# A new entrance for a segmented attention and feed-forward kernel: loads on SyncE's queue in large packets, noises added by GpSimd, projections behind weight halves, four bursts of sines, new early orders

## The chip, the cores and the metric

One Trainium2 chip, 8 NeuronCores, each of which computes one batch element of 4096 rows; nothing is exchanged between them. The metric is the device time of the slowest core in microseconds (us).

## What is computed

```python
# x [8, 4096, 1024]; H 8 heads, DK = DV = 64, segments of L = 256 rows
xn = (x - mean) / sqrt(var + 1e-5)                       # over the 1024 columns
q, k, v = xn @ Wq, xn @ Wk, xn @ Wv                      # [1024, 512] each, by head and segment
sq, sk = elu(q) + 1, elu(k) + 1
# over the 16 segments in order, mem [64, 64] = 0 and z [64, 1] = 1/64 at first
att_mem = (sq @ mem) / (sq @ z)
mem, z  = mem + sk.T @ v, z + sum(sk)
att     = sigmoid(betas) * att_mem + (1 - sigmoid(betas)) * softmax(q @ k.T / 8) @ v
ffn     = sqrt((xn @ cos(theta + theta_noise))**2 + (xn @ sin(phi + phi_noise))**2)
y       = x + att @ Wo + ffn                             # theta, phi and noises [1024, 1024]
```

## The kernel before

Every core keeps all weights in SBUF as bf16 and works through 16 segments of 256 rows. Each engine runs its own program, and all five programs walk the same list, `PLAN`: a sequence of blocks (op, segment, part), written out by hand as strings and unrolled by `make_plan` (line 46). An engine does its share of each block in that order and waits on semaphores for the others, so the order of the strings is the order of every engine's queue. ENTER stands for what comes before segment 0, FIRST to FOURTH for segments 0 to 3, FULL for segments 4 to 14, FINAL for the last. A name's number is the part; a suffix (=, -, ') or the table `behind` shifts the segment.

The blocks: st, lnsc, lnsh, af make the layer norm of a segment (statistics and normalising on VectorE, two small functions on ScalarE); t transposes the normalised rows (128 rows each part), on TensorE for segments 0 to 3 and by DMA later. q, k, v are the projections (line 368 to 399), four parts each: TensorE fills a PSUM bank pair, ScalarE empties it behind part 3 (for q and k with two activations, the second gives the exponential for elu); elq and elk finish elu on VectorE, n transposes elu(k). ps is one block of scores (two heads by two, one of 4 a segment), es its row maximum on VectorE (line 590) and four exponentials on ScalarE (line 713); in the plan, s0 is ps and es of part 0. z transposes the exponentials; for segments 0 to 2 this is on TensorE, and the copy out of PSUM is VectorE's for parts 0 and 2 and ScalarE's (line 718) for parts 1 and 3. a reads the memory, mu updates it, vg scales v by 1 - gate, av multiplies the exponentials with v, x transposes the result, w is the output projection (VectorE adds it to the x tile `xr_sb`, line 632), c and e are the cosine products of the first and second 128 rows, d and g the sine products, mg and fin the square root and the last sum, after which SyncE stores. ldx and ldr are loads of x for the norm and for the residual.

PSUM has four pairs of banks. D0 and D1 (`pd`) go in turns to the dense blocks q, k, v, c, d, e, g, w. M0 (`pm`) is shared by ps, a and av, and M1 by the transposes and mu until the last transpose on TensorE. `ring_tables` (line 84) gives every block its place, and a block waits until the last user of that place is emptied.

The entrance: SyncE's queue (line 827 to 834) loads the identity, x of segment 0, betas, the halves of wq and wk, x of segment 1, and the halves of wv, in rows of 512 floats. The weights come as fp32 into space that is free later: wq in `xr_sb`, wk in the place of cos_b, wv in that of sin_b. W blocks cast them to bf16, four on ScalarE and two on VectorE. G makes the gate from betas (ScalarE, then four small VectorE instructions on one partition), GS spreads it over the partitions with TensorE. Z blocks are idle matmuls. The angles go through GpSimd's queue (line 769 to 803): theta or phi is loaded in eight pieces of 1 MB into `fbuf`, the noise is added onto each by an accumulating DMA, and an F block of ScalarE (line 725) takes the sine of 2048 columns (the cosine by a bias of pi/2). c needs F0 to F3, d needs F0 to F7. wo is loaded and cast by GpSimd's queue. A load into `xr_sb` for the residual waits for the sines that read it (line 823).

## Time and profile before

| what | value |
|---|---|
| median of 3 runs | 578.28 us (577.23 to 667.1) |
| profiled execution, its own time | 576.74 us |
| its span, slowest core (3) | 575.0 us (the cores: 568.2 to 575.0) |
| outside the span | 1.7 us |
| TensorE busy | 529.3 us, 92% |
| VectorE, ScalarE busy | 378.9 us, 357.8 us |
| GpSimd busy | 20.4 us |
| moved by DMA | 101.72 MB |

PE is TensorE's matmuls, PEld its weight loads, DVE VectorE, ACT ScalarE, POOL GpSimd and SP SyncE; a q behind the name is its queue. Busy times leave out waits. In a timeline the first number is the start from the beginning of the span, the second the duration, "x8" the count of instructions put together, and the bracket says how long the engine had been idle and what released it. TensorE's clock is given as a share of 2.4 GHz.

### The profile page before, as it was taken

How to read it: one execution, taken by the hardware profiler on the slowest of the kernel's cores; microseconds unless marked ns; L12 is line 12 of the kernel's file. 1: busy time of each engine (PE TensorE's matmuls, PEld its weight loads, DVE VectorE, ACT ScalarE, POOL GpSimd, SP SyncE). 2: the span in 40 equal slices, each digit the busy share in tenths (PEclk: the TensorE clock that was granted, in tenths of full speed). 3: DMA queues.
4: the chain of work that ended last, by engine and by line, in shares of the span. 5: the costliest groups of instructions: out<-in, count | busy, mean ns of one | idle time of the engine just before them, and what ended most of it. 6: DMA issues, size and time to landing. Idle time of an engine off the chain costs nothing.

```text
span 575.0 us, 11597 instructions; the slowest of 8 cores (568.2 to 575.0 us)
## 1 busy us (share of the span) xinstructions
PE 529.3 (92%) x4019; PEld 299.5 (52%) x4081; DVE 378.9 (66%) x624; ACT 357.8 (62%) x534; POOL 20.4 (4%) x32
## 2 busy tenths in 40 slices
PE   5737976989999999999999999999999999999996
PEld 2425653645644646455564646464645556464442
DVE  4365674649585686767676767868676767646555
ACT  2535777586775756647474757575674747475754
POOL 2012130100000000000000000000000000000000
PEclk9785996999999999999999999999999999999999
DMA  7999999954129766675768476676787583844445
GB/s 196 332 323 234 278 259 216 254 181 111 38 97 257 211 115 220 129 221 117 213 114 203 146 162 204 120 229 123 209 137 230 119 174 91 167 113 108 141 100 185
DMA packets 129034, 101.72 MB, mean 177 GB/s; under 512 B 108881, under 2 KB 108881, under 8 KB 128978
## 3 DMA queue, kind: packets, MB, share of 16 engines
q1 hardware_dynamic: 124098, 83.15, 56.4%
q0 software_dynamic: 4880, 17.83, 13.2%
q8 instruction: 34, 0.56, 0.4%
q14 instruction: 22, 0.18, 0.1%
...
## 4 chain that ended last, share of the span: by engine, by line
PE 71%; ACT 10%; DVE 8%; issue 8%; DMA 2%; SPq 0%; DVEq 0%; ACTq 0%
PE pd L507 36%; PE pd L395 9%; PE pd L489 8%; PE pd L381 8%; ACT Pn L713 4%; DVE st L520 4%; PE pm L420 3%; DVE nm L590 3%; PE pm L468 2%; DMA xr_sb<-wq 2%; ACT ek L691 2%; PE pm L440 1%; PE pm L452 1%; PE pm L429 1%; ACT sin_b L725 1%
## 5 line engine op out<-in xcount | busy, mean ns | idle before, releaser
L507 PE MATMUL pd<-sin_b,xnT 128*128 128x512 bf16 x486 | 116.6, 379 | 2.4 <-ACT rr L729 0.8
L713 ACT ACTIVATE Pn<-pm,nm 128x256 bf16<-128x256 f32 x256 | 100.6, 483 | 26.7 <-DVE nm L590 26.0
L507 PE MATMUL pd<-cos_b,xnT 128*128 128x512 bf16 x495 | 115.3, 379 | 1.1 <-issue 0.2
L590 DVE TENSOR_REDUCE nm<-pm 128x4 f32<-128x1024 f32 x64 | 77.9, 1218 | 30.2 <-PE pm L420 30.0
L507 PEld LDWEIGHTS pd<-cos_b,xnT 128*128 128x128 bf16 x512 | 48.5, 98 | 54.2 <-issue 0.6
L507 PEld LDWEIGHTS pd<-sin_b,xnT 128*128 128x128 bf16 x512 | 47.0, 98 | 54.8 <-issue 5.5
L381 PE MATMUL pd<-xnT,wq_b 128*128 128x256 bf16 x512 | 64.4, 286 | 5.1 <-ACT wq_b L668 4.0
L729 ACT ACTIVATE rr<-pd 128x1024 bf16<-128x1024 f32 x32 | 32.8, 1025 | 56.8 <-PE pd L507 56.8
L745 ACT ACTIVATE lns<-ss,cb 128x1024 f32<-128x1024 bf16 x31 | 35.6, 1149 | 41.7 <-DVE ss L636 41.7
L489 PE MATMUL pd<-wo_b,aT 128*128 128x512 bf16 x243 | 59.6, 379 | 2.0 <-issue 1.9
L395 PE MATMUL pd<-wv_b,xnT 128*128 128x512 bf16 x251 | 59.9, 388 | 0.4 <-issue 0.2
L381 PE MATMUL pd<-xnT,wk_b 128*128 128x256 bf16 x512 | 59.5, 273 | 0.3 <-ACT wk_b L668 0.3
L381 PEld LDWEIGHTS pd<-xnT,wq_b 128*128 128x128 bf16 x512 | 52.0, 103 | 14.5 <-issue 6.3
L739 ACT ACTIVATE stg<-pd 128x1024 bf16<-128x1024 f32 x31 | 32.0, 1031 | 37.1 <-PE pd L507 37.1
L381 PEld LDWEIGHTS pd<-xnT,wk_b 128*128 128x128 bf16 x512 | 49.5, 98 | 9.8 <-issue 1.2
L520 DVE BATCH_NORM_STATS2 st<-x_sb 128x6 f32<-128x512 f32 x64 | 39.8, 678 | 7.1 <-DMA x_sb<-x 7.1
L641 DVE TENSOR_TENSOR xr_sb<-xr_sb,lns 128x1024 f32<-128x1024 f32 x31 | 37.3, 1204 | 6.0 <-ACT lns L747 5.7
L632 DVE TENSOR_TENSOR xr_sb<-pd,xr_sb 128x1024 f32<-128x1024 f32 x31 | 37.8, 1219 | 2.6 <-DMA xr_sb<-x 1.9
L395 PEld LDWEIGHTS pd<-wv_b,xnT 128*128 128x128 bf16 x256 | 24.0, 99 | 28.6 <-issue 3.4
L489 PEld LDWEIGHTS pd<-wo_b,aT 128*128 128x128 bf16 x256 | 23.8, 98 | 27.7 <-issue 0.7
L420 PE MATMUL pm<-kT,qT 64*128 64x256 bf16 x256 | 23.9, 280 | 13.6 <-ACT Pn L713 10.5
L608 DVE RECIPROCAL rd<-pm 128x8 f32<-128x8 f32 x32 | 6.6, 206 | 44.9 <-PE pm L468 44.8
...
## 6 DMA issues: line engine op xcount, KB each, us to landing
...
xr_sb<-x SPq DMA_DIRECT2D x16, 1024.0 KB, 6.4
...
xr_sb<-wq SPq DMA_DIRECT2D x2, 1024.0 KB, 11.4
cos_b<-wk SPq DMA_DIRECT2D x2, 1024.0 KB, 16.3
sin_b<-wv SPq DMA_DIRECT2D x2, 1024.0 KB, 17.4
stg<-th POOLq DMA_DIRECT2D x2, 1024.0 KB, 10.6
stg<-thn POOLq DMA_DIRECT2D x2, 1024.0 KB, 12.5
```

The costliest lines, as they stand in the source:

```text
L381: t = e.matmul(pd[:, 256 * n:256 * n + 256], w_b[:, 512 * kt + 128 * n:512 * kt + 128 * n + 128], xnT[s % NXT][:, 256 * kt:256 * kt + 256] ...
L395: t = e.matmul(pd[:, 512 * u:512 * u + 512], xnT[s % NXT][:, 256 * kt + 128 * u:256 * kt + 128 * u + 128], wv_b[:, 512 * kt:512 * kt + 512 ...
L420: t = e.matmul(pm[:, 512 * bank + 256 * sl:512 * bank + 256 * sl + 256], qT[s % 2][r:r + 64, 256 * jj + 128 * u:256 * jj + 128 * u + 128], ...
L489: t = e.matmul(pd[:, 512 * half:512 * half + 512], aT[s % NAT][:, 256 * ft + 128 * u:256 * ft + 128 * u + 128], wo_b[:, 1024 * ft + 512 * ...
L507: t = e.matmul(pd[:, 512 * half:512 * half + 512], xnT[s % NXT][:, 256 * kt + 128 * u:256 * kt + 128 * u + 128], w_b[:, 1024 * kt + 512 * ...
L520: t = e.bn_stats(st6[:, 12 * n + 6 * k:12 * n + 6 * k + 6], x_sb[s % 2][:, o:o + 512])
L590: e.reduce_max(nm[:, 4 * n:4 * n + 4], Mp[SLOT["ps", s, n]][:, :].rearrange("p (g c) -> p g c", c=256), axis=AX.X, negate=True).then_inc(m ...
L632: e.tensor_tensor(xs, pd[:, :], xs, ALU.add).then_inc(r1_done[u], 1)
L641: e.tensor_tensor(xs, xs, lns[:, :], ALU.add).then_inc(fin_done, 1)
L713: t = e.activation(Pn[u][:, 256 * h:256 * h + 256], pm[:, 256 * g:256 * g + 256], AF.Exp, bias=nm[:, 4 * n + g:4 * n + g + 1])
L729: e.activation(rr[s % 2][u], Dp[SLOT["rr", s, u]][:, :], AF.Square).then_inc(rr_done[u], 1)
L745: e.activation(lns[:, :], ss[:, :], AF.Ln, bias=cb[:, 2:3]).then_inc(log_done, 1)
```

## The change

- The host lays the weights out so that a row of the loaded tile is contiguous: wq, wk, wv as [256, 2048] halves, wo as [128, 4096], theta beside its noise as [1024, 2048], phi likewise. The packets grow from 2 KB to 8 KB.
- SyncE's queue issues every load of the entrance ahead of the plan: x 0, identity, wq, betas, wk, x 1, wv, then 16 angle chunks (1 MB, 128 rows of angle and noise side by side) with x 2 to x 5 between them, and the two first residual tiles. wo stays on GpSimd's queue.
- GpSimd casts the first half of wq and both of wv, does the four gate instructions, and adds the noises: 16 chunks, four instructions of 256 columns each. Chunk c comes into buffer c mod 4 (`stg` 0 and 1, `xr_sb` 0 and 1). The sums of chunks 0 to 9 go to the place of sin_b, those of 10 to 15 stay in their own buffer.
- The casts of wk go to VectorE, that of the second half of wq is shared by ScalarE and VectorE. The first normalised half is ScalarE's.
- The F blocks are four bursts: 4096 columns, 4096 columns, 2048 + 1024 + 1024, and four of 1024.
- For segment 0, q, k and v run through the k tiles in the outer loop, parts 0 and 1 behind the first half of the weights and 2 and 3 behind the second.
- ps(0,1) takes a D pair, t(0,1) takes M0, the gate M1. The Z blocks of ENTER are gone. ENTER to THIRD are new; FOURTH changes up to a1, and from there on the plan is what it was.

```diff
-ENTER = "Z2 W0 W1 G q0 q1 q2 q3 Z4 W2 W3 GS Z3 k0 k1 st0 st1 k2 k3 lnsc lnsh af0 af1 ldx"
-FIRST = """s0 elq- t0- s1 W4 W5 elk- s2 t1- q0 st0 n- s3 z0 q1 q2 st1 z1 q3 a0 k0 k1 z2 lnsc k2 a1 lnsh k3 elq z3 af0
-    v0- v1- elk v2- v3- t0 v0 af1 vg- L0 v1 v2 F0 F1 t1 L1 av0 mu n av1 v3 x0 vg ldx"""
-SECOND = """q0 s0 st0 x1- q1 q2 q3 k0 k1 a0 st1 k2 k3 s1 z0 elk z1 s2 s3 z2 lnsc lnsh v0 af0 z3 af1 t0 v1 a1 v2 F2 F3 mu
-    av0 n v3 e0 e1 elq t1 e2 e3 x0 c0 av1 c1 c2 c3 vg ldx"""
-THIRD = """k0 F4 F5 a0 x1- k1 s0 k2 k3 q0 q1 st0 q2 s1 st1 q3 z0 c0 s2 z1 c1 c2 c3 s3 e0 lnsc z2 R0 e1 e2 a1 R1 elk lnsh
-    e3 elq v0 v1 z3 av0 v2 af0 mu t0 af1 n v3 av1 w0- w1- w2- x0 t1 w3- vg F6 F7 ldx"""
-FOURTH = """w2- w3- s0 z0 w0- w1- st0 x1- d0= d1= d2= d3= k0 s1 z1 k1 k2 k3 q0 q1 mg0= a0 q2 q3 st1 lnsc a1 g0= g1= g2=
+ENTER = "W1 G q0 q1 q2 q3 W2 k0 k1 W3 GS k2 k3"
+FIRST = """st0- ps0 ps1 es0 st1- lnsc- W4 v0- v1- es1 lnsh- af0- af1- t0- ps2 es2 W5 v2- t1- v3- elq- q0 z0 q1 z1 ps3 es3 q2 vg-
+    q3 elk- k0 a0 z2 k1 n- a1 st0 k2 z3 st1 k3 lnsc elq v0 mu av0 lnsh v1 af0 af1 t0 F0 v2 av1 t1 v3 x0 elk vg"""
+SECOND = """x1- s0 q0 st0 q1 s1 z0 q2 n- st1 q3 s2 z1 k0 lnsc k1 a0 s3 z2 k2 lnsh k3 a1 F1 z3 elk elq af0 af1 v0 t0 v1 mu av0 t1 v2
+    av1 v3 vg x0 c0 c1 c2 c3 e0 e1 e2 e3"""
+THIRD = """x1- s0 q0 st0 q1 c0 s1 z0 n- q2 q3 c1 s2 z1 c2 c3 st1 k0 k1 a0 s3 z2 k2 k3 lnsc e0 a1 F2 z3 elk e1 lnsh e2 e3 elq af0
+    v0 mu af1 v1 av0 t0 n v2 v3 t1 av1 vg x0 F3 ldx"""
+FOURTH = """x1- s0 z0 w0= w1= st0 w2= w3= d0= d1= d2= d3= k0 s1 z1 k1 k2 k3 w0- w1- q0 q1 mg0= a0 q2 q3 st1 lnsc w2- w3- a1
+    g0= g1= g2= s2 mu g3= lnsh af0 c0 fin0= c1 c2 c3 d0- af1 mg1= av0 d1- fin1= d2- d3- mg0- R2 s3 g0- elk fin0- g1-
...
+    ang_in = (stg[0][:, :], stg[1][:, :], xr_sb[0][:, :], xr_sb[1][:, :])
+    ang_sum = [sin_stage[:, 1024 * (c % 4):1024 * (c % 4) + 1024] for c in range(8)]
+    ang_sum += [sin_stage[:, 2048 + 1024 * c:3072 + 1024 * c] for c in range(2)]
+    ang_sum += [ang_in[c % 4][:, 0:1024] for c in range(10, 16)]
+    sines = (((cos_b[:, 0:4096], sin_stage, 4),), ((cos_b[:, 4096:8192], sin_stage, 8),),
+             ((sin_b[:, 0:2048], sin_stage[:, 2048:4096], 10), (sin_b[:, 2048:3072], ang_sum[10], 11),
+              (sin_b[:, 3072:4096], ang_sum[11], 12)),
+             tuple((sin_b[:, 1024 * c - 8192:1024 * c - 7168], ang_sum[c], c + 1) for c in range(12, 16)))
...
                     if s == 0:
-                        e.wait_ge(sine_done, 4 if kind == "rr" else 8)
+                        e.wait_ge(sine_done, 2 if kind == "rr" else 9)
...
             elif op == "F":
-                e.wait_ge(d_a[fslot[n]], 16 * fturn[n])
-                if n >= 4:
-                    e.wait_ge(sine_done, 4)
-                bias = {"bias": cb[:, 0:1]} if n < 4 else {}
-                e.activation(fsrc[n][2], fbuf[n], AF.Sin, **bias).then_inc(sine_done, 1)
+                for dst, src, sums in sines[n]:
+                    e.wait_ge(sum_done, sums)
+                    if n == 2:
+                        e.wait_ge(sine_done, 2)
+                    bias = {"bias": cb[:, 0:1]} if n < 2 else {}
+                    e.activation(dst, src, AF.Sin, **bias).then_inc(sine_done, 1)
...
+        def cast(n):
+            e.wait_ge(d_w[n], 16)
+            e.tensor_copy(w_part(n), wstage[n]).then_inc(w_cast[n], 1)
...
+        cast(4)
+        cast(5)
+        for c in range(16):
+            if c in (0, 2):
+                e.wait_ge(w_cast[4 + c // 2], 1)
+            elif c == 4:
+                e.wait_ge(sine_done, 1)
+            elif c == 8:
+                e.wait_ge(sine_done, 2)
+            e.wait_ge(d_ang[c % 4], 16 * (c // 4 + 1))
+            src = ang_in[c % 4]
+            for m in range(4):
+                o = 256 * m
+                t = e.tensor_tensor(ang_sum[c][:, o:o + 256], src[:, o:o + 256], src[:, 1024 + o:1280 + o], ALU.add)
+            t.then_inc(sum_done, 1)
+            if c == 11:
+                e.dma_start(wo_b[:, :], wo_d[:, :]).then_inc(d_wo, 16)
...
+        def load_angles(c):
+            if c in (2, 3):
+                e.wait_ge(w_cast[c - 2], c - 1)
+            elif 4 <= c < 14:
+                e.wait_ge(sum_done, c - 3)
+            elif c >= 14:
+                e.wait_ge(sine_done, c - 10)
+            e.dma_start(ang_in[c % 4], ang_d[c // 8][128 * (c % 8):128 * (c % 8) + 128, :]).then_inc(d_ang[c % 4], 16)
...
             else:
-                e.wait_ge(sine_done, 5 + f)
+                e.wait_ge(sine_done, 8 + f)
...
+        load_x(0)
         e.dma_start(ident[:, :], id_d[:, :]).then_inc(d_ident, 16)
-        load_x(0)
+        load_w(0)
+        load_w(1)
         e.dma_start(gate_in, bet_d[0:1, :]).then_inc(d_betas, 16)
-        for n in range(4):
-            load_w(n)
+        load_w(2)
+        load_w(3)
         load_x(1)
-        for n in (4, 5):
-            load_w(n)
+        load_w(4)
+        load_w(5)
+        load_angles(0)
+        load_angles(1)
+        load_x(2)
+        for c in range(2, 6):
+            load_angles(c)
+        load_x(3)
+        for c in range(6, 12):
+            load_angles(c)
+        load_x(4)
+        for c in range(12, 16):
+            load_angles(c)
+        load_x(5)
+        load_xr(0)
+        load_xr(1)
```

## Rows read from the trace of the kernel before

**Rows 1.** The page, the span in 40 slices of 14.4 us

```profile
PEclk9785996999999999999999999999999999999999
DMA  7999999954129766675768476676787583844445
```

**Rows 2.** Busy time by stretch; columns PE, PEld, DVE, ACT, POOL, clock, DMA share, GB/s

```profile
74.00:90.00 16.00, 9.94 (x103) 7.53 (x102) 9.21 (x14) 10.77 (x18) 3.42 (x4) 0.85 1.02 236
90.00:101.40 11.40, 9.20 (x87) 4.58 (x85) 6.47 (x14) 8.71 (x11) 0.00 (x0) 0.76 1.01 224
...
154.30:575.00 420.70, 413.42 (x3073) 225.06 (x3072) 288.28 (x464) 262.23 (x405) 0.00 (x0) 1.00 0.65 159
```

**Rows 3.** Timeline of TensorE at full clock: start us, us, line, operation, count

```profile
117.36 0.40 PE L420 MATMUL pm<-kT,qT 64*128 64x256 bf16 x4 [0.51 <-ACT Pn L713]
...
120.95 0.39 PE L420 MATMUL pm<-kT,qT 64*128 64x256 bf16 x4 [0.74 <-ACT Pn L713]
121.28 0.62 PE L429 MATMUL pm<-ident,Pn 128*128 128x128 bf16 x8
...
154.29 0.30 PE L440 MATMUL pm<-mz,sqT 64*128 64x65 bf16 x8
...
170.06 3.62 PE L395 MATMUL pd<-wv_b,xnT 128*128 128x512 bf16 x16
173.51 3.62 PE L507 MATMUL pd<-sin_b,xnT 128*128 128x512 bf16 x16
...
191.92 3.66 PE L381 MATMUL pd<-xnT,wk_b 128*128 128x256 bf16 x32
195.41 3.66 PE L381 MATMUL pd<-xnT,wq_b 128*128 128x256 bf16 x32
```

**Rows 4.** Timeline of the entrance, all engines

```profile
2.04 0.98 POOL L766 MEMSET v<- 128x1056 bf16 x1
...
12.64 1.91 ACT L668 ACTIVATE wq_b<-xr_sb 128x2048 bf16<-128x2048 f32 x1 [1.31 <-DMA xr_sb<-wq]
...
18.60 6.13 PE L381 MATMUL pd<-xnT,wq_b 128*128 128x256 bf16 x32 [3.77 <-ACT wq_b L668]
...
23.40 1.23 DVE L548 CAST wk_b<-cos_b 128x2048 bf16<-128x2048 f32 x1 [0.30 <-DMA cos_b<-wk]
...
28.91 3.65 PE L381 MATMUL pd<-xnT,wk_b 128*128 128x256 bf16 x32 [0.30 <-ACT wk_b L668]
```

**Rows 5.** Timeline of segments 0 to 2, all engines

```profile
55.41 1.04 PE L381 MATMUL pd<-xnT,wq_b 128*128 128x256 bf16 x8
...
65.52 0.69 DVE L545 COPY xnT<-pm 128x1024 bf16<-128x1024 bf16 x1 [1.02 <-PE pm L365]
...
70.78 1.02 PE L395 MATMUL pd<-wv_b,xnT 128*128 128x512 bf16 x4
...
80.06 1.28 DVE L520 BATCH_NORM_STATS2 st<-x_sb 128x6 f32<-128x512 f32 x2
...
81.90 1.02 ACT L691 ACTIVATE ek<-pd 128x1024 bf16<-128x1024 f32 x1
...
88.97 0.61 PE L420 MATMUL pm<-kT,qT 64*128 64x256 bf16 x4 [3.20 <-ACT Pn L713]
...
89.69 1.23 DVE L590 TENSOR_REDUCE nm<-pm 128x4 f32<-128x1024 f32 x1 [2.58 <-PE pm L420]
...
91.06 1.57 ACT L713 ACTIVATE Pn<-pm,nm 128x256 bf16<-128x256 f32 x4 [2.24 <-DVE nm L590]
...
101.39 1.89 PE L507 MATMUL pd<-cos_b,xnT 128*128 128x512 bf16 x8
```

**Rows 6.** ScalarE line 725, the sines: ns min/median/max

```profile
L725 ACT ACT_TABLE_LOAD  x3: 1283/1283/1283, 66.1 to 136.0; - x3
L725 ACT ACTIVATE cos_b<-stg,cb x2: 1986/1994/2003, 67.4 to 69.3; 128x2048 bf16<-128x2048 f32 x2
```

**Rows 7.** The page, DMA issues: KB each, us to landing

```profile
xr_sb<-x SPq DMA_DIRECT2D x16, 1024.0 KB, 6.4
```

More of the change, by code:

```diff
@@ L356, in tensor_program @@
                 e.wait_ge(g_low, 1)
+                for used in used_before(("gate",)):
+                    e.wait_ge(*used)
                 for m, part in enumerate((gate_hi, gate_mid, gate_low)):
-                    t = e.matmul(M0[:, 0:512], ones_r[:, :], part, start=(m == 0), stop=(m == 2))
+                    t = e.matmul(gate_bank, ones_r[:, :], part, start=(m == 0), stop=(m == 2))
                 t.then_inc(gate_mm, 1)
             elif op == "t" and s < TURN:
-                e.wait_ge(xn_done, 2 * s + n + 1)
+                bank = turn_bank((op, s, n))
+                e.wait_ge(xn_done[n], s + 1)
                 for used in used_before((op, s, n)):
```

235 lines of the change are left out of this document (107 added, 128 removed).

## Prediction

> **What bounds the kernel now.** I read the strips of the page first. TensorE's clock and the DMA row show two kernels in one: a first seventh with a broken clock and DMA engines that never rest, then a clock of 9 tenths and more to the end [rows 1]. The table by stretch says the same in numbers: from 154.3 us on TensorE is busy 413.42 of 420.70 us at clock 1.00, while 74 to 90 had 9.94 of 16 us at 0.85 and 90 to 101.4 a clock of 0.76 [rows 2]. So the time is TensorE's work at full clock, plus what the entrance wastes.
>
> How much it wastes can be counted. The first block that both plans reach after the same set of TensorE blocks, and behind which the plans are alike, is a(3,1): the memory read of rows 128 to 255 of segment 3. Ahead of it stand 20 q, 20 k and 44 v, c, d, e and w blocks, and 61 small ones. At full clock 32 q matmuls take 3.49 us from start to start (191.92 to 195.41), so a block of 8 takes 0.87; 16 of v take 3.45 (170.06 to 173.51), so a block of 4 takes 0.86 [rows 3]. That is 34.9 + 38.0 us. The small ones take 0.2 to 0.5 us (ps 0.33, from 120.95 to 121.28 [rows 3]; an estimate of 0.38 on average), 23 us. In all 95.9 us of useful work. The block starts at 154.29 [rows 3], so the waste ahead of it is 58.4 us. I call "waste" at any point the time minus the useful work so far. Before, it is 40.8 us at the end of q of segment 1 (56.4), 41.6 at the end of v of segment 1 (71.7), 55.2 at the end of v of segment 2 (101.4) [rows 5], 58.4 at the end. The change is worth 58.4 minus its own waste at a(3,1), and the rest of the program follows unchanged: its 420.7 us are TensorE's.
>
> **The change, part by part.** The Z blocks of the entrance go. They were filler where TensorE waited for weights; nothing waits for them, so they are worth 0; the price could be a lower clock ahead of q and k, but q already ran 32 matmuls in 6.13 us against 3.49 [rows 4, 3]. I take 0, ends -1 and +3.
>
> *Weights.* The first half of wq landed at 12.6 us [rows 4]. Large packets and its place right behind x may give 0.6 us. Its cast moves from ScalarE (1.91 us) to GpSimd. The trace has no GpSimd cast: the nearest rows are its memset, 1056 columns of bf16 in 0.98 us, which for 2048 makes 1.9, and VectorE's cast of the same tile, 1.23 [rows 4]. I take 2.5 us, ends 1.2 and 5. q starts on the first half at 14.5 instead of 18.6, takes 6.1 us at the low clock, and ends near 21; k runs behind halves cast by VectorE and the gate, and ends at 26 instead of 32.6 [rows 4]. GpSimd's four gate instructions lie under q. Then the v weights, GpSimd casts of 2.5 us at 28 and 31, let v of segment 0 run inside the softmax of segment 0, whose second score block now has a bank of its own: v ends near 39, q of segment 1 near 44. The waste there is 44 - 18.6 of useful work = 25.4 us against 40.8: a lead of 15.
>
> *VectorE.* Between the last row maximum of segment 0 (42.3) and the first normalised half of segment 2, VectorE's order now holds 13 instructions: the maximum 1.23, two statistics of 1.28, copies of 0.69 [rows 5] and others of 0.2 to 0.9; by their rows 13 us, with 0.1 us between each 14.5. TensorE gets to t(2,0) at 53 and waits till 57. v of segment 1 ends at 60.2, useful 29.6: waste 30.6, the lead is 11.
>
> *SECOND.* A softmax round on one bank is 3.6 us (scores 117.36, 120.95 [rows 3]): scores, maximum 1.23, exponentials 1.57 [rows 5]. The new order puts dense work between rounds, 1.7, 3.0 and 2.6 us of it, where the old had it in front. But the sines of F0 cost a table load of 1.28 [rows 6] ahead of the first exponential and again behind it, VectorE does elk and vg before the first maximum, and the fourth score block takes bank M0 behind a(1,0), thus behind the third exponential and a division. I get ps(1,3) at 79 us: useful 38, waste 41.
>
> *The sine bursts.* F1 is one activation of 4096 columns, 3.9 us by two of 1.99, plus the table 1.28 [rows 6]. It stands in ScalarE's order between ek of segment 2 and its copy for z(1,3). TensorE's t(3,0) takes the bank that this copy empties. From ps(1,3): exponential ends at 3.4, kT 4.4, ek 5.4 (1.02 each [rows 5]), F1 10.6, copy 11.6; TensorE gets there at 5. It waits 6 to 6.8 us. I take 6, ends 2 (F1 earlier than kT would allow) and 7. This costs the clock too: behind such waits the stretch 90 to 101.4 was granted 0.76 of 2.4 GHz, so part of it ran at 1.2 [rows 2]; I take 1.5 us. Waste 48.5 at v of segment 2; before it was 55.2. THIRD has two rounds with too little between (2 and 1 us) and one n behind a VectorE copy: 4 us, waste 52.5 at the scores of segment 2, 57.5 before (the fourth round ends 3.6 us behind 120.95 [rows 3], useful work then 67.4).
>
> *The tail of the entrance.* Here the new loads form a chain that the old had not. Angle chunks 14 and 15 go where sums 10 and 11 lay, so they wait for F2's second and third sine; the last two sines wait for these chunks' sums; xr_sb is angle buffer 2 and 3, so its first x tile waits for the eighth sine; the residual add of w(0,0) on VectorE waits for that tile, and d(0,0) for the bank which it empties. From the end of k of segment 3: ek 3.5 (with lnsc), table 1.28, sines 1.95 and 1.0 to 7.7; chunk 14 lands 5.5 later (1024 KB take 6.4 from issue [rows 7], less in an emptier queue), sum 2.7 to 16, sine 17, the tile 5.5 to 22.8, the add 1.2 to 24. TensorE has 14.5 us of useful work before d(0,0), and a wait of 3 for the copy behind F2. The tail thus wastes 24 - 14.5 = 9.5; before, the same stretch rose by 1. I take 8.5 as the DMA rings are then idle, ends 5 and 12, and 1 us of clock. Waste at a(3,1): 52.5 + 8.5 + 1 = 62.
>
> *Adds on GpSimd.* Sixteen chunks of 1024 columns in four instructions. No row shows one: a memset writes 1056 columns in 0.98 us [rows 4], an add moves three streams, so 2.7 us a chunk; ends 1.2 and 6. At 2.7 they hide under the 3.2 us that a chunk's 1 MB takes at 330 GB/s, and no sine waits for a sum but the last two. The Trainium skill (GPSIMD Engine Reference, Performance versus the Vector engine) puts a two-input add of 2048 fp32 columns at 4497 ns; by it a chunk would be 2.2 us and three more dispatches (an estimate), the forecast still 580. No trace of before shows it.
>
> *Moved DMAs.* SP's queue now carries all loads in front of the plan; x5 and both xr tiles stand in front of ldx 6. The wait of the first xr tile holds only x 6, needed after 150 us. wo goes out behind the twelfth sum (about 95 us) and is needed at 115: nothing, 2 if it takes 17. The noise accumulations on GpSimd's queue go; the DMA share of 1.02 [rows 2] falls, which no engine had waited for beyond the waits counted.
>
> The sum: 62 - 58.4 = +3.6 us on the profiled execution of 576.7, 580.3. That run is 1.5 us under the median of 578.3; within what I can tell, the forecast is **580 us**, no change that can be told (the bound is 2%, 11.6 us).
>
> **Rivals.** *The lead is kept (faster).* 15 us of lead at q(1) is the firmest term. If F1 gets in earlier or z(1,3)'s copy isn't late, and the rounds of SECOND run without gaps, the waste grows only by 1 to v(1), 9 over the rounds, and the tail's 8.5: 25.4 + 19 = 44, or 562 us. For it: the gap 80 to 93 us in which TensorE waited for exponentials (3.20 before 88.97 [rows 5]) had no dense work, now it has. Against: the bank order, which is in the code. 0.27.
>
> *GpSimd and VectorE hold each other (slower).* Adds fill most of 35 to 110 us. If a VectorE instruction that reads two tiles of SBUF waits for the add piece in flight (0.7 us), 14 such a segment over 2.5 segments make up to 24 us on VectorE, which is on TensorE's path at t(2), the maxima and xn; half of it, 12 us, reaches the path: 592 us. It decides once a piece is longer than 0.4 us. The Trainium skill (SBUF — State Buffer, SBUF: two separate sides) names the mechanism: the port pair that the two share is an exclusive lock, and the later one blocks for the whole instruction. The trace of before has no GpSimd arithmetic beside VectorE and bears on it neither way. 0.18.
>
> *The packets do nothing.* Weights land as before: +0.6 us and the rest of the sum as it is, 581. 0.08.
>
> **How the numbers follow.** The forecast has 0.47, its own range 570 to 588 by the ends of F1 and the tail. Faster by over 2% is the first rival and nothing else, 0.27; slower by over 2% is the second, 0.18; within 2% 0.55. The range that leaves 2 in 10 out: 559 to 592.
>
> **What would show it.** In the changed profile: q starts by 15 us and q of segment 1 ends near 44; GpSimd casts of 2 to 3 us and add pieces of 0.7; TensorE idle some 6 us before t(3,0) with ScalarE's F1 ahead of the copy; VectorE waiting for xr_sb<-x ahead of the first residual add, with TensorE idle before d(0,0); a(3,1) at 158. I am wrong if that block comes before 147, if pieces of adds take over 1 us, or if the stretch behind a(3,1) isn't 420.7 us.

## The result and the profile after

The changed kernel takes 601.9 us (median of 4 runs, 601.2 to 602.25) where the kernel before takes 577.75: a ratio of 1.0425 with a 95% interval of 1.0412 to 1.0437. It is slower by 24 us; the forecast was 580 us with a range of 559 to 592. One of the four runs of the kernel before (667.1 us) was in a slower state of the chip, and the ratios here leave such runs out. The page of the profiled execution (602.25 us, its slowest core spans 600.7):

```profile
span 600.7 us, 11661 instructions; the slowest of 8 cores (590.7 to 600.7 us)
...
PE 532.6 (89%) x4000; PEld 301.1 (50%) x4063; DVE 382.8 (64%) x620; ACT 352.6 (59%) x533; POOL 63.4 (11%) x87
...
PEclk9889877989699999999999999999999999999999
DMA  8999551603941986657676858574759573853555
```

The strips answer to [rows 1]. The DMA row has a hole from slice 5 on, where the one before was full up to slice 8: transfers bound less than they did. The clock is higher in slices 2 and 4, and broken up to slice 11, where the one before was broken up to slice 7. The table by stretch (columns as in [rows 2]) puts the boundary where both plans have reached a(3,1), now at 179.2 us:

```profile
0.00:74.00 74.00, 44.35 (x376) 28.53 (x379) 45.79 (x75) 32.60 (x47) 38.38 (x53) 0.93 0.88 285
74.00:90.00 16.00, 11.73 (x97) 8.68 (x98) 7.22 (x12) 10.68 (x23) 0.61 (x1) 0.71 0.61 196
90.00:110.00 20.00, 13.29 (x119) 7.92 (x119) 11.59 (x21) 8.87 (x7) 11.86 (x17) 0.81 0.32 104
110.00:150.00 40.00, 30.28 (x266) 18.71 (x268) 18.80 (x35) 27.41 (x38) 6.86 (x12) 0.94 0.29 70
150.00:179.20 29.20, 23.39 (x127) 12.14 (x128) 10.61 (x15) 13.12 (x18) 5.73 (x8) 0.78 0.72 196
179.20:600.00 420.80, 409.53 (x3022) 225.11 (x3072) 288.80 (x462) 259.93 (x403) 0.00 (x0) 1.00 0.64 159
```

The last window ends at 600.0 and the span at 600.7, so behind a(3,1) lie 421.5 us, 420.7 before [rows 2]. The loss is ahead of it but for 0.8 us: 179.2 - 154.3 = 24.9 us of the 25.7 by which the spans differ. The kernel before was at full clock and nearly without a gap from 110 us on:

```profile
110.00:150.00 40.00, 38.58 (x326) 22.59 (x324) 27.89 (x45) 31.43 (x43) 0.97 (x1) 1.00 0.54 142
```

In the changed one TensorE is busy 30.28 of these 40 us, and behind them its clock is 0.78. What it waited for in the first 200 us (us in total, times, longest):

```profile
PE pm L373 <- DVE xn L559: 7.1, 2, 3.7
PE pm L438 <- ACT Pn L729: 7.1, 2, 5.3
PE pm L373 <- ACT PT L734: 6.4, 1, 6.4
PE pd L525 <- DVE xr_sb L645: 4.8, 1, 4.8
PE pm L495 <- DVE aT L631: 3.3, 2, 2.6
...
PE pm L365 <- POOL rr L798: 2.3, 1, 2.3
```

Their places, in TensorE's timeline (start us, us, line, operation, count):

```profile
44.79 1.92 PE L398 MATMUL pd<-xnT,wq_b 128*128 128x256 bf16 x16
...
75.91 0.61 PE L438 MATMUL pm<-kT,qT 64*128 64x256 bf16 x4 [5.30 <-ACT Pn L729]
...
82.00 1.91 PE L398 MATMUL pd<-xnT,wk_b 128*128 128x256 bf16 x16
...
86.57 0.40 PE L438 MATMUL pm<-kT,qT 64*128 64x256 bf16 x4 [1.25 <-DVE t L612]
...
87.38 3.50 PE L398 MATMUL pd<-xnT,wk_b 128*128 128x256 bf16 x16
...
98.99 1.01 PE L373 MATMUL pm<-ident,xn 128*128 128x128 bf16 x8 [6.44 <-ACT PT L734]
...
151.03 5.74 PE L507 MATMUL pd<-wo_b,aT 128*128 128x512 bf16 x15 [0.34 <-DVE aT L631]
161.57 5.78 PE L525 MATMUL pd<-sin_b,xnT 128*128 128x512 bf16 x16 [4.80 <-DVE xr_sb L645]
...
179.22 0.30 PE L458 MATMUL pm<-mz,sqT 64*128 64x65 bf16 x8
```

The reader is to see four things: q of segment 1 ends at 46.7 (44.79 + 1.92), 9.7 us sooner than before [rows 5]; from there each wait stands at a place of the order; behind waits the same work is slower (16 k matmuls take 3.50 us at 87.38, where the granted clock is 0.51, and 1.91 us at 82.00, five microseconds earlier; 16 d matmuls take 5.78 at a clock of 0.61, 3.62 at full clock [rows 3]); and d(0,0), the first d block, starts at 161.57. The other engines at these places, first ScalarE around the second and the last sine burst:

```profile
91.89 1.02 ACT L707 ACTIVATE ek<-pd 128x1024 bf16<-128x1024 f32 x1
92.93 1.28 ACT L742 ACT_TABLE_LOAD   x1
94.23 3.71 ACT L742 ACTIVATE cos_b<-sin_b,cb 128x4096 bf16<-128x4096 f32 x1
97.84 1.00 ACT L734 ACTIVATE PT<-pm 128x1024 bf16<-128x1024 bf16 x1
...
152.14 1.06 ACT L742 ACTIVATE sin_b<-xr_sb 128x1024 bf16<-128x1024 f32 x1 [2.85 <-POOL xr_sb L812]
```

VectorE ahead of the first maximum of segment 1, and ahead of the first residual add:

```profile
69.50 1.81 DVE L599 TENSOR_TENSOR vg<-v,omg 128x512 bf16<-128x512 bf16 x2
...
71.56 1.21 DVE L603 TENSOR_REDUCE nm<-pm 128x4 f32<-128x1024 f32 x1
...
160.19 1.23 DVE L645 TENSOR_TENSOR xr_sb<-pd,xr_sb 128x1024 f32<-128x1024 f32 x1 [8.17 <-DMA xr_sb<-x]
```

GpSimd's casts, the gate's first and last instruction, two chunks of adds, and the last two:

```profile
12.36 1.89 POOL L788 CAST wq_b<-xr_sb 128x2048 bf16<-128x2048 f32 x1 [8.42 <-DMA xr_sb<-wq]
18.96 1.63 POOL L792 CAST rr<-lns 1x512 bf16<-1x512 f32 x1 [4.71 <-ACT lns L693]
...
22.76 1.95 POOL L798 TENSOR_TENSOR rr<-lns,rr 1x512 bf16<-1x512 f32 x1
...
68.12 6.49 POOL L812 TENSOR_TENSOR sin_b<-xr_sb 128x256 f32<-128x256 f32 x8
...
149.28 5.55 POOL L812 TENSOR_TENSOR xr_sb<-xr_sb 128x256 f32<-128x256 f32 x8 [33.12 <-DMA xr_sb<-phi]
```

Counted as waste (time minus useful TensorE work so far), the two kernels and the forecast stand like this; each value after is a time in the trace of the slowest core minus the useful work up to it:

```
point         time after   waste after   forecast   before   lead over before
q(1) end         46.7         28.1         25.4      40.8       +12.7
v(1) end         65.4         35.8         30.6      41.6        +5.8
ps(1,3)          86.57        48.7         41         -
v(2) end        106.5         59.8         48.5      55.2        -4.6
ps(2,3)         131.97        66.6         52.5      57.5        -9.1
a(3,1)          179.22        83.3         62        58.4       -24.9
```

The entrance begins ahead of the old one and loses on every stretch behind it. The experiments ask which orders or resources lose it. Two theories stood at first (the expectations add others and say what each means): A, the order (bursts, sums, loads and VectorE's operations stand ahead of what TensorE needs), and B, the adds on GpSimd slow VectorE, whatever the order.

### The profile page after: what moved, and what is told of

Read it like the earlier page. It is cut to its first block, busy times and chain, and to the rows that moved or that the text cites. A ratio compares the mean times of both kernels' runs of the same rounds, so it can differ in the third digit from the quotient of the medians.

```text
span 600.7 us, 11661 instructions; the slowest of 8 cores (590.7 to 600.7 us)
## 1 busy us (share of the span) xinstructions
PE 532.6 (89%) x4000; PEld 301.1 (50%) x4063; DVE 382.8 (64%) x620; ACT 352.6 (59%) x533; POOL 63.4 (11%) x87
## 4 chain that ended last, share of the span: by engine, by line
PE 62%; DVE 12%; ACT 10%; issue 9%; DMA 4%; POOL 1%; SPq 0%; DVEq 0%; ACTq 0%; POOLq 0%
PE pd L525 34%; PE pd L413 8%; PE pd L507 7%; DVE st L538 5%; ACT Pn L729 4%; PE pd L398 4%; DVE nm L603 3%; PE pm L438 3%; PE pm L486 2%; ACT ek L707 2%; DMA xr_sb<-wq 2%; DMA xr_sb<-phi 1%; DMA xr_sb<-x 1%; PE pm L458 1%; PE pm L470 1%
## 5 line engine op out<-in xcount | busy, mean ns | idle before, releaser
L525 PE MATMUL pd<-sin_b,xnT 128*128 128x512 bf16 x487 | 118.7, 385 | 7.4 <-DVE xr_sb L645 4.8
L729 ACT ACTIVATE Pn<-pm,nm 128x256 bf16<-128x256 f32 x252 | 98.9, 483 | 33.8 <-DVE nm L603 33.8
L603 DVE TENSOR_REDUCE nm<-pm 128x4 f32<-128x1024 f32 x63 | 76.6, 1218 | 37.2 <-PE pm L438 37.0
L746 ACT ACTIVATE rr<-pd 128x1024 bf16<-128x1024 f32 x32 | 32.8, 1024 | 54.7 <-PE pd L525 54.7
L507 PE MATMUL pd<-wo_b,aT 128*128 128x512 bf16 x241 | 61.5, 391 | 2.2 <-issue 1.7
L398 PE MATMUL pd<-xnT,wq_b 128*128 128x256 bf16 x480 | 58.7, 281 | 0.8 <-ACT ek L707 0.6
L398 PE MATMUL pd<-xnT,wk_b 128*128 128x256 bf16 x480 | 57.4, 277 | 0.0
L398 PEld LDWEIGHTS pd<-xnT,wq_b 128*128 128x128 bf16 x480 | 47.7, 101 | 9.1 <-issue 2.6
L398 PEld LDWEIGHTS pd<-xnT,wk_b 128*128 128x128 bf16 x480 | 47.3, 99 | 9.0 <-issue 0.2
L413 PEld LDWEIGHTS pd<-wv_b,xnT 128*128 128x128 bf16 x256 | 24.2, 101 | 28.9 <-issue 5.3
L438 PE MATMUL pm<-kT,qT 64*128 64x256 bf16 x252 | 23.3, 278 | 12.7 <-ACT Pn L729 7.1
```

Source lines behind the costliest of these rows:

```text
L398: t = e.matmul(pd[:, 256 * n:256 * n + 256], w_b[:, 512 * kt + 128 * n:512 * kt + 128 * n + 128], xnT[s % NXT][:, 256 * kt:256 * kt + 256] ...
L413: t = e.matmul(pd[:, 512 * u:512 * u + 512], xnT[s % NXT][:, 256 * kt + 128 * u:256 * kt + 128 * u + 128], wv_b[:, 512 * kt:512 * kt + 512 ...
L438: t = e.matmul(pm[:, 512 * bank + 256 * sl:512 * bank + 256 * sl + 256], qT[s % 2][r:r + 64, 256 * jj + 128 * u:256 * jj + 128 * u + 128], ...
L507: t = e.matmul(pd[:, 512 * half:512 * half + 512], aT[s % NAT][:, 256 * ft + 128 * u:256 * ft + 128 * u + 128], wo_b[:, 1024 * ft + 512 * ...
L525: t = e.matmul(pd[:, 512 * half:512 * half + 512], xnT[s % NXT][:, 256 * kt + 128 * u:256 * kt + 128 * u + 128], w_b[:, 1024 * kt + 512 * ...
L603: e.reduce_max(nm[:, 4 * n:4 * n + 4], psum[SLOT["ps", s, n]][:, :].rearrange("p (g c) -> p g c", c=256), axis=AX.X, negate=True).then_inc ...
```

## The experiments

Ratios are against the kernel before on the same chip (577 to 578 us); "as built" is the changed kernel, and "less" is against it unless something else is named. A difference between two experiments under some 2 us can't be told from the intervals of their ratios.

**Where F1 stands.**

```diff
 SECOND  ... k3 a1
-F1 z3
+z3 F1
 elk elq ...
```

> The changed kernel with F1 behind z(1,3) in SECOND, nothing else. Theory A (the orders: what ScalarE does behind a burst of sines is what TensorE waits for): TensorE's wait of 6.4 us for ScalarE's copy ahead of t(3,0) goes, and the next to be late is VectorE's normalised half, some 3 us earlier; 3 to 5 us less, 597 to 599. Theory B (GpSimd's adds slow VectorE through the shared port and that is what costs): within 1 us of 601.9, since t(3,0) then waits for VectorE as long. Theory C (the tail chain of sines, chunks and the first x tile sets the end, and its start hangs on sines): nothing of it comes back, because the chain starts at F2, or all of it does, because F2 follows the same amount earlier; the tail keeps its length of 27 us from the end of k of segment 3 to d(0,0).

598.45 us, ratio 1.0375 [1.0357, 1.0393]: 3 us less. The 6.44 ahead of t(3,0) became 3.59, and now waits for VectorE's xn; d(0,0) starts 2.5 earlier and there waits 6.55 instead of 4.80. F1's place is one cause, and half of its wait was covered by the next one.

**The chain of the last loads.** Sums 10 and 11 go to tiles of their own (xnT buffer 4 and lns), so that chunks 14 and 15 wait only for sums. As that tile is needed later, SyncE's first transpose into the rows of segment 4 now waits for the fourth sine (not shown):

```diff
-    ang_sum += [ang_in[c % 4][:, 0:1024] for c in range(10, 16)]
+    ang_sum += [xnT[4][:, :].bitcast(F32), lns[:, :]]
+    ang_sum += [ang_in[c % 4][:, 0:1024] for c in range(12, 16)]
...
-            elif 4 <= c < 14:
+            elif c >= 4:
                 e.wait_ge(sum_done, c - 3)
-            elif c >= 14:
-                e.wait_ge(sine_done, c - 10)
```

> The changed kernel with the sums of chunks 10 and 11 put into other tiles (the transposed rows of segment 4 and the row of logarithms, both unused then), so that the loads of chunks 14 and 15 wait for sums 11 and 12 only, not for the fourth and fifth sine. Orders as they are. Theory C (the chain F2, chunk 14, sum 15, F3, x tile, add, d(0,0)): ScalarE's F3 runs through without its waits of 2.9 and 1.7 us, the eighth sine ends near 150.4 instead of 153, d(0,0) starts 3 to 4 us earlier, 598 us. The rest of the chain (x tile behind the sine) stays. Theories A of the bursts alone and B say nothing here: under B the adds only move from 149 to about 117 to 123 us, which would cost VectorE up to 1 us there: 602.

598.24 us, 1.0367 [1.035, 1.0384]: 3.7 us less, as the chain says. F3 runs without its waits of 2.85 and 1.72 us, and TensorE's wait ahead of d(0,0) is 3.26 for 4.80.

**F2 and F3 one stretch earlier.**

```diff
 SECOND  ... c0 c1 c2 c3
+F2
 e0 e1 e2 e3
 THIRD   ... e0 a1
-F2 z3 elk ... vg x0 F3 ldx
+z3 F3 elk ... vg x0 ldx
```

> The changed kernel with only the places of two bursts moved: F2 from THIRD into SECOND behind c3, where the sine table is still loaded, and F3 from the end of THIRD to F2's old place, behind z(2,3). Theory C: sum 10 to 12 are there at 110 us, so chunks 14 and 15 are loaded from 115 on, F3 waits for nothing, the x tile lands before w(0,0), the waits of 8.2 us on VectorE and 4.8 us on TensorE and the slow clock of 150 to 167 us go: 12 to 16 us less, 586 to 590. Theory A for ScalarE's load: F2 in front of the evictions of e costs up to 4 us in SECOND, so a net of 8 to 12, 590 to 594. Theory B: no change beyond 2 us, 600 to 602.

592.02 us, 1.026 [1.0245, 1.0276]: 10 us less by moving two words. No engine waits for an x tile any more, and d(0,0) follows w(0,0) at once:

```profile
148.18 5.30 PE L507 MATMUL pd<-wo_b,aT 128*128 128x512 bf16 x16
153.32 3.62 PE L525 MATMUL pd<-sin_b,xnT 128*128 128x512 bf16 x16
...
168.81 0.30 PE L458 MATMUL pm<-mz,sqT 64*128 64x65 bf16 x8
```

a(3,1) starts 10.4 us earlier (179.22 - 168.81), of which 2.2 is the clock alone in the d block, 3.62 for 5.78.

**Copies in place of the adds.** The instructions stand where the adds stood, with one input; the kernel leaves out the angles, so its results are wrong:

```diff
-  t = e.tensor_tensor(ang_sum[c][:, o:o + 256], src[:, o:o + 256], src[:, 1024 + o:1280 + o], ALU.add)
+  t = e.tensor_copy(ang_sum[c][:, o:o + 256], src[:, 1024 + o:1280 + o])
```

> The changed kernel with each of GpSimd's 64 adds replaced by a copy of one input (the angles are left out, the noises alone go into the sines), so GpSimd reads one stream and is faster. Theory B (the adds hold the port that VectorE needs and are too slow themselves): VectorE's vg pair falls from 1.6 to 1.8 us to 0.75, rk from 0.94 to 0.42, xn from 2.17 to 1.54; all in all 8 us or more less, under 594. Theories A and C (orders and the chain): VectorE's pieces get shorter but only 2 to 4 us of it are on the path; sums 15 and 16 come 4 us earlier for the chain; 595 to 599.

598.26 us, 1.0361 [1.0344, 1.0378]: some 4 us less (3.6 by the medians). VectorE at the place shown above:

```profile
67.57 0.75 DVE L599 TENSOR_TENSOR vg<-v,omg 128x512 bf16<-128x512 bf16 x2
...
68.57 1.21 DVE L603 TENSOR_REDUCE nm<-pm 128x4 f32<-128x1024 f32 x1
```

The pair of vg takes 0.75 us for 1.81; the maximum, which reads PSUM, takes 1.21 both times. So B's mechanism is real. Its price as built, slower VectorE instructions and later sums together, is some 4 us, or a little more, as a vg piece still took up to 0.62 us beside the copies. It doesn't carry the result of 24 us. It isn't paid in one place either: from the first to the second score block of segment 1 the time falls from 7.55 to 6.31 us, and the rest of the gain lies ahead of that and behind it.

**vg behind the maximum.** If B costs through this one place, moving the elu of k and vg away from it should give the same:

```diff
 end of FIRST:     ... av1 t1 v3 x0
-elk vg
 start of SECOND:  x1- s0
+elk- vg-
 q0 st0 q1 ...
```

> The changed kernel with the elu of k and the scaled v of segment 1 behind the first maximum of SECOND, nothing else. In the changed kernel these four VectorE instructions took 0.65, 0.89 and 1.81 us, partly beside GpSimd's adds, and TensorE waited 5.3 us for the exponential behind them. Theory A with B (the adds cost only where VectorE's two-input instructions stand in front of what TensorE waits for): the exponential comes 3.3 us earlier, and 2.5 to 3.3 us come back, 598.5 to 599.5; with it the larger part of what the copies for adds gave back. Without it (the wait moves on to the next maximum): under 1 us.

598.69 us, 1.0356 [1.0326, 1.0385]: 3 to 4 us less, with the adds left as they are. The two gains are of one size, but not the same gain. Here all of it lies between the first and the second score block (4.86 us for 7.55), because 3.35 us of VectorE's work (0.65, 0.89 and 1.81) left the path; at the prices that these instructions have undisturbed, 0.42, 0.69 and 0.75, half of it (1.86) would have stood there without any adds. So it is the place in the order that is shown to cost here, and contention is a part of it, 1.2 us by the copies. Both changes together weren't tried in this kernel.

**The identity ahead of x.**

```diff
+        e.dma_start(ident[:, :], id_d[:, :]).then_inc(d_ident, 16)
         load_x(0)
-        e.dma_start(ident[:, :], id_d[:, :]).then_inc(d_ident, 16)
```

> The changed kernel with the identity loaded ahead of x again. Theory D (the block of 20 idle matmuls waits for the identity, which lands at 9.0 us behind x, and holds the transposes and q): q starts at 14.5 to 15 instead of 17.25, and the gain is carried through softmax 0 only so far as the x of segment 1 (27.8 us) and the cast halves of wv (30 and 34 us) are not late: 0.5 to 2 us less. If the entrance's start is worth nothing because loads are late anyway (theory E), within 0.5 us of the changed kernel. A slower result would be the clock: q ran at full clock only because the idle block stood right in front of it.

601.64 us, 1.0419 [1.0385, 1.0453]: no difference that can be told, within 2 us either way. The idle matmuls begin at 4.47 us for 9.03 and q at 14.35 for 17.25, but k only at 20.40 for 20.74, as it waits for VectorE's cast of wk (0.84 us). Most of the earlier start is gone by then.

**The rounds put in order.** To the early F2 and F3 comes a mended SECOND and THIRD: vg behind the maximum, statistics behind z0, the fourth score block not behind a0, z3 and af1 ahead of F1 (elk and vg leave the end of FIRST, and F2 and F3 stand as in the run above; not shown):

```diff
-SECOND  x1- s0 q0 st0 q1 s1 z0 q2 n- st1 q3 s2 z1 k0 lnsc k1 a0 s3 z2 k2 lnsh k3 a1 F1 z3 elk elq af0 af1 v0 ...
+SECOND  x1- s0 q0 elk- vg- q1 s1 z0 st0 q2 n- q3 s2 z1 k0 st1 lnsc k1 s3 z2 k2 a0 lnsh af0 k3 a1 z3 af1 F1 elk elq v0 ...
-THIRD   ... c1 s2 z1 c2 c3 st1 k0 k1 a0 s3 z2 k2 k3 lnsc ...
+THIRD   ... c1 s2 z1 c2 c3 st1 k0 k1 s3 z2 k2 a0 k3 lnsc ...
```

> The kernel with the early F2 and F3 (592.0), and the order inside SECOND and THIRD mended where its trace shows TensorE waiting: the elu of k and the scaled v behind the first maximum, a(1,0) and a(2,0) behind the fourth score block, n behind another projection block, the normalised halves of segment 3 and z(1,3) ahead of F1. Theory A (each of these waits is caused by the place of one block): the waits of 5.3 us for the exponential, 1.26 twice, 6.4 at t(3,0), 1.5 twice go or halve: 8 to 12 us less, 580 to 584. If instead ScalarE and VectorE are simply full there (theory F), the waits move to other blocks and under 4 us come back: 588 or more.

583.42 us, 1.0105 [1.0074, 1.0135]: another 9 us. With the order changed in three of the plan's strings, and no instruction, 18.5 of the 24 us are gone.

**Everything mended.** To that, the identity first, the spread of the gate behind v of segment 0 instead of ahead of k's third part, and the normalising of segment 2 ahead of elq and the memory update:

```diff
-W3 GS k2 k3
+W3 k2 k3
-v2- t1- v3- elq-
+v2- t1- v3- GS elq-
-st0 k2 z3 st1 k3 lnsc elq v0 mu av0 lnsh v1 af0 af1 t0 F0
+st0 k2 z3 st1 lnsc k3 lnsh af0 af1 v0 mu av0 elq v1 t0 F0
```

> As the run with the rounds reordered, and the identity first, the gate's spread on TensorE and VectorE behind v of segment 0, and the normalised halves of segment 2 ahead of the elu of q and the memory update. Theory A: the wait of 2.3 us for GpSimd's gate goes, the one of 3.4 us at t(2,0) falls to about 1; with the run before it 575 to 581, about the kernel before. Theory F: within 2 us of the run with the rounds reordered.

582.92 us, 1.0099 [1.0074, 1.0124]: 0.5 us under the last, less than can be told. Its windows, to compare with [rows 2]:

```profile
74.00:90.00 16.00, 11.48 (x143) 7.97 (x140) 10.33 (x20) 13.19 (x20) 0.81 (x2) 0.99 0.66 219
90.00:110.00 20.00, 14.53 (x103) 7.54 (x104) 9.82 (x18) 11.84 (x12) 17.67 (x25) 0.96 0.69 175
110.00:159.30 49.30, 44.20 (x350) 26.70 (x349) 26.71 (x46) 31.82 (x46) 6.62 (x10) 0.91 0.55 143
```

v of segment 2 ends at 93.9 (waste 47.1, eight better than before's 55.2), and a(3,1) starts at 159.27 (waste 63.4, five worse). The early lead survives SECOND now and is lost in THIRD. This order is called the mended kernel from here on.

**The mended kernel with copies.** The angles are left out again.

> The kernel with all orders mended (582.9), GpSimd's adds replaced by copies of one input again (the angles are left out, the noises alone go into the sines). What GpSimd's adds still cost where the orders are mended: theory B, 3 to 4 us as in the changed kernel, 579 to 580, so that the new entrance with its adds can't reach the kernel before by orders alone; if the orders were what turned VectorE's slow pieces into TensorE's waits, under 1 us, 582 to 583.

578.27 us, 1.0018 [1.0003, 1.0033]: 4.6 us less than the mended kernel. Up to the first score block of segment 2 only 0.4 us differ (101.16 for 101.52), less than two cores of one run do; then comes F2. With adds, its last two sines start at 101.44 and 104.17 after waits of 0.61 and 1.68 for GpSimd; with copies they run in one piece from 100.36, and the second score block starts at 106.30 for 109.17. From the first to the second block it is 5.14 us for 7.65. Here the adds cost mainly by ending late, and not by holding VectorE (5.5 to 6.3 us for two chunks, 3.2 with copies).

**THIRD filled between the rounds.** F2 at the start of THIRD, q and c blocks behind the first scores, k blocks behind the second.

```diff
-THIRD  x1- s0 q0 st0 q1 c0 s1 z0 q2 n- q3 c1 s2 z1 c2 c3 st1 k0 k1 s3 z2 k2 a0 k3 lnsc e0 a1 z3 F3 ...
+THIRD  F2 x1- s0 q0 st0 q1 q2 q3 c0 c1 c2 c3 s1 z0 n- k0 k1 k2 s2 z1 k3 st1 lnsc e0 e1 s3 z2 e2 a0 e3 lnsh af0 v0 a1 z3 F3 ...
```

> The kernel with all orders mended (582.9), and THIRD laid out anew: F2 at its head, behind the eviction of e(0), in front of the first exponential; q and c of segment 2 and 1 between the first two score blocks, k and e between the others; F3 behind z(2,3) as before. In the mended kernel THIRD loses 10 us where the kernel before loses 2.5 (waste 47.1 at the end of v of segment 2, 57.4 at the end of v of segment 3). Theory A: the waits of 2.5 us for the eviction behind F2, 1.86 and 1.78 for exponentials and the slow clock behind them go, 4 to 6 us less, 577 to 579, no better than the kernel before. If GpSimd's sums set the pace there (theory H: four adds of 0.8 us a chunk behind F1, twelve sums not before 104 us), F2 at the head waits for nothing either way, so the run can't be above 581 under A; 582 or more means that the work of ScalarE in THIRD is what fills it.

584.36 us, 1.0119 [1.0102, 1.0137]: no gain, where 4 to 6 us were expected. The waits moved to the memory reads (2.63 ahead of a(2,0)) and to av (1.77), and the one ahead of x stayed (1.93).

**THIRD in the old order.**

```diff
-THIRD  x1- s0 q0 st0 q1 c0 s1 z0 q2 n- q3 c1 s2 z1 ... (F2 in SECOND, F3 behind z3)
+THIRD  k0 F2 a0 x1- k1 s0 k2 k3 q0 q1 st0 q2 s1 st1 q3 z0 n- c0 s2 z1 c1 c2 c3 s3 e0 lnsc z2 e1 e2 a1 F3 elk lnsh ...
```

> The mended kernel (582.9 us) stays 5 us above the one before, and its waste grows from 47 at 94 us to 63 at a(3,1) where the kernel before's grew by 3. This run gives THIRD the order that it had before the change as far as the program allows: F2 behind the first k block instead of in front of three e blocks and the first score block, the first memory read and two k blocks ahead of the first score block, F3 behind the last exponential's work. Theory A (the rest is again the order: a burst of 6 us with a table load stands ahead of the exponential of s0 and of the evictions, and the rounds have no filler): 576 to 580 us, the wait of 2.5 for ScalarE's rr and the first wait for an exponential gone. Theory B (ScalarE is full in THIRD whatever the order): 582 to 585 us, as when the filler was moved the first time.

580.75 us, 1.0069 [1.0044, 1.0094], between the two theories and at A's edge. By the medians that is 2 us less than the mended kernel, but the intervals of the two ratios overlap. The wait for rr is gone and the first wait for an exponential is 0.60; waits of 2.34 for the copy of z(2,3) and 1.97 ahead of x stand in THIRD in turn. a(3,1) starts at 157.85 for 159.27.

**And SECOND's end mixed as well**: `av1 e0 v3 e1 e2 x0 c0 vg e3 c1 c2 c3` for `av1 v3 vg x0 c0 c1 c2 c3 e0 e1 e2 e3`.

> The same THIRD, and the end of SECOND mixes the cosine and sine blocks with the v and memory blocks instead of putting all seven behind them. Theory A: 575 to 579 us, a little under the run beside it, because the normalised tiles and v's evictions get dense work beside them. Theory B: no difference from the run beside it.

581.11 us, 1.0065 [1.0041, 1.0088]: no difference, as theory B had it.

**No table changes.** The mended kernel with the identity function for the sine; the sines are left out.

```diff
-                    e.activation(dst, src, AF.Sin, **bias).then_inc(sine_done, 1)
+                    e.activation(dst, src, AF.Identity, **bias).then_inc(sine_done, 1)
```

> The mended kernel with the identity function in place of the sine in all four bursts: the same activations of the same sizes, but no table loads, 1.28 us each way. What is left out is the sine of the angles, so the tables hold the angles themselves. If the table changes stand on the path (two per burst, F2 and F3 at least): 578 to 580 us. If they lie in ScalarE's idle time: 582 to 583 us.

577.97 us, 1.0024 [1.0008, 1.0039]: 4 to 5 us less than the mended kernel, the lower end of the 578 to 580 expected with the tables on the path. Up to the first score block of segment 2 the two are equal (101.42 and 101.52), the second differs by 2.3 (106.86), the fourth by 3.7 (116.70 for 120.36), and a(3,1) by 4.1. So the burst that costs most is F2. In the mended kernel its last two sines, and what follows them, stand like this on ScalarE:

```profile
101.44 1.06 ACT L742 ACTIVATE sin_b<-xr_sb 128x1024 bf16<-128x1024 f32 x1 [0.61 <-POOL xr_sb L812]
104.17 1.06 ACT L742 ACTIVATE sin_b<-xr_sb 128x1024 bf16<-128x1024 f32 x1 [1.68 <-POOL xr_sb L812]
105.14 1.01 ACT L746 ACTIVATE rr<-pd 128x1024 bf16<-128x1024 f32 x1
106.16 1.28 ACT L729 ACT_TABLE_LOAD   x1
107.45 1.57 ACT L729 ACTIVATE Pn<-pm,nm 128x256 bf16<-128x256 f32 x4
```

The scores that this exponential needs were ready at 101.9 and their maximum at 103.2. Three things stand between: late sums, the sines, the table. None is new by itself: the kernel before has as many table loads in its first 165 us (seven), and one of them stands behind sines and ahead of the same exponential:

```profile
110.64 3.70 ACT L725 ACTIVATE sin_b<-xr_sb 128x2048 bf16<-128x2048 f32 x2
114.35 1.28 ACT L713 ACT_TABLE_LOAD   x1
```

There the sines wait for nothing, the load begins 0.6 us behind the maximum (112.49 + 1.23), in the mended kernel 3.0 us behind it, and from the first to the second score block it is 5.37 us, 7.65 in the mended kernel, 5.14 with copies and 5.44 without tables. What is new is how long the exponential stands behind the burst. Without its tables the kernel before wasn't run, so the 4 to 5 us are a price of tables in this order, and not a share of the difference between the two kernels.

**The old kernel with large packets.** From the other side: only the layout of wq, wk and wv changes, one descriptor row of 8 KB for four of 2.

```diff
-            e.dma_start(wstage[n].rearrange("p (k m) -> p k m", k=4),
-                        w_d.rearrange("(k p) m -> p k m", p=128)).then_inc(d_w[n], 16)
+            e.dma_start(wstage[n], w_d).then_inc(d_w[n], 16)
```

> The kernel before, with wq, wk, wv laid out by the host so that the packets have 8 KB instead of 2 KB, nothing else. If packets of 2 KB limited the loads (theory G), the first half of wq lands at 11.5 to 12 instead of 12.6 us and the last half of wv 2 us earlier, and 1 to 3 us come back at the end, 574 to 576. If they did not, within 0.5 us of the kernel before.

575.36 us, 0.9971 [0.9949, 0.9993]: 0.3% less, the fastest kernel of this study. The start of the first cast of wq doesn't explain it: over the eight cores it lies between 11.85 and 12.85 us before and between 11.14 and 13.10 here. Where the 0.3% comes from stays open.

**The same with dense work between the rounds of segment 1.**

```diff
-SECOND  q0 s0 st0 x1- q1 q2 q3 k0 k1 a0 st1 k2 k3 s1 z0 elk z1 s2 s3 z2 lnsc lnsh v0 af0 z3 ...
+SECOND  q0 s0 st0 x1- q1 q2 q3 s1 z0 k0 st1 k1 s2 z1 lnsc k2 k3 s3 z2 a0 elk lnsh af0 v0 z3 ...
```

> The kernel before with the large packets (575.4) and SECOND's order mended after the pattern that the reordered rounds showed: blocks of k of segment 2 between the second, third and fourth score block instead of in front of them, a(1,0) behind the fourth, the rest as it was. Theory A (a softmax round of 3.6 us on one bank costs TensorE what isn't put between its blocks, in either kernel): of the 10 us that TensorE waited for exponentials up to 93 us, 6 go, and with them the slow clock of 80 to 100 us: 3 to 6 us less, 569 to 572. If the loads set the pace up to c(0,0) in the kernel before (theory E: F2 and F3 wait for the noises of the angles anyway), within 1 us of 575.

575.51 us, 0.9983 [0.997, 0.9996]: no gain over the packets alone, where 3 to 6 us were expected. TensorE's timeline:

```profile
78.15 0.39 PE L418 MATMUL pm<-kT,qT 64*128 64x256 bf16 x4 [1.53 <-ACT Pn L711]
...
85.33 0.39 PE L418 MATMUL pm<-kT,qT 64*128 64x256 bf16 x4 [0.89 <-ACT Pn L711]
...
90.01 0.40 PE L438 MATMUL pm<-mz,sqT 64*128 64x65 bf16 x8 [3.16 <-ACT Pn L711]
...
94.35 1.01 PE L363 MATMUL pm<-ident,xn 128*128 128x128 bf16 x8 [1.27 <-ACT PT L716]
```

The three score waits (1.53, 0.90 and 0.89; two are shown) are short, as meant, and the fourth exponential, now queued behind kT's and ek's evictions, gives the time back at 90.01. t(3,0) starts at 94.35, 22.0 us behind the first q block of segment 2 (72.31); with the packets alone it is as long (69.82 to 91.83).

## Why the prediction was wrong

Its frame held: the stretch behind a(3,1) measured 421.5 us for 420.7, with 95.9 us of useful work ahead of it, so only the waste was at issue. It forecast +3.6 us and got +24.9. The excess of 21.3 over the forecast grows on every stretch, by the table above: 2.7, 2.5, 2.5, 3.6, 2.8 and 7.2 us.

The step that failed is the term for the clock. From v(1) on, 31.4 us of waste were forecast: 28.9 of waits, and for the clock 1.5 behind F1 and 1 in the tail, nothing elsewhere. Waste can be split in the trace into time in which TensorE is idle, and busy time beyond the useful work:

```
stretch               us     idle   busy   useful   busy - useful   granted clock
v(1) to ps(1,3)      21.2     9.9   11.3     8.3         3.0            0.84
ps(1,3) to v(2)      19.9     6.7   13.2     8.8         4.4            0.74
v(2) to ps(2,3)      25.5     4.7   20.8    18.7         2.1            0.93
ps(2,3) to a(3,1)    47.3    10.9   36.4    30.5         5.9            0.86
together             113.8   32.1   81.7    66.3        15.4
```

At full clock busy time exceeds useful work too, by 3% (29.34 against 28.5 us from 124.9 us on in the kernel before), which is 2 us of the 15.4. So the waits were forecast well, 28.9 for 32.1, though not each at its place, and the clock was forecast at 2.5 and cost 12 to 13. That is over half of the 16.1 us of excess behind v(1). The other steps, in the prediction's order:

- *Weights, GpSimd's casts.* "I take 2.5 us": 1.89, better than taken. But "q starts at 14.5" missed: 20 idle matmuls that open both plans wait for the identity, which now lands behind x, so they began at 9.03 instead of 4.08, and q behind them at 17.25. In turn q ran at full clock (3.65 for the 6.1 taken). Putting the identity first changed nothing in the time that can be told. "GpSimd's four gate instructions lie under q" missed: they take 1.63, 1.14, 0.60 and 1.95 us, begin at 18.96, and TensorE waited 2.3 for the last. End of q of segment 1: 46.7 for 44.
- *VectorE's 14.5 us ahead of t(2,0).* The wait was there (3.40 for 4), but t(2,0) came at 60.86 for 57, behind slower two-input operations and the later start.
- *SECOND.* The step counted the sines, elk and vg, and took rounds of 3.6 us. The first round alone cost a wait of 5.30. elk and vg took 3.35 us where 1.86 is their undisturbed price, and the slow clock behind the wait had no term (3.0 in the table above).
- *F1.* "TensorE waits 6 to 6.8": 6.44. The 1.5 us for the clock was the miss, with 4.4 in the table above: k at 87.38 took 1.6 us more than at full clock, and the blocks around t(3,0) were slow again. The stretch cost 11.1 us for 7.5.
- *THIRD.* 4 us taken, 6.8 measured: 4.7 idle, and the clock.
- *The tail.* The chain was foreseen link by link, and the trace shows each link: F2's sines, chunk 14 (GpSimd waited 33.12 for it), the sum, F3 (waits of 2.85 and 1.72), the x tile (VectorE waited 8.17), d(0,0) (4.80). Taken 9.5 with its clock, measured 16.7, the largest miss of a stretch: 10.9 idle for 8.5, and the clock for 1. Of that 4.3 is in two blocks: w(0,0) took 2.1 and d(0,0) 2.2 us more than at full clock. The two experiments that shorten the chain gave 3.7 and 10 us; they shorten the same chain, and don't add.
- *Moved DMAs* cost nothing that the trace shows, and the packets of the weights give 0.3% by themselves.

Of the rivals, "the lead is kept" fell: the lead of 12.7 us at q(1) was real, and not one point behind had it. "GpSimd and VectorE hold each other" had the sign, not the cause: its mechanism is shown at some 4 us as built, where 12 were priced, and 592 us doesn't reach 602. "The packets do nothing" is about true for this kernel.

The error of method was to price the waits and leave out what they do to the clock of the work behind them. The orders are the cause that was shown: without changing one instruction, 601.9 us become 582.9, and about 581 with THIRD as before. The waste at a(3,1) is then 63.4 and 62 us; the 62 are what had been forecast for the order as built, which is luck, as the forecast was for another order. The last 4 to 6 us over the kernel before are explained only in part. In the mended kernel F2 ahead of a softmax costs: 4.6 us come back by copies, 4 to 5 by leaving out the tables. How much these two overlap wasn't tried, nor either of them in the order with THIRD as before, and what the adds would cost in a better place stays open. That the early lead can't be turned into time is seen and not shown: between v(2) and a(3,1) the waste grows by 16 us in the mended kernel, where the old one had 3.
